# Attention and a quantised layer on one core: products with v paired in odd slots, the units placed anew

### What does this kernel compute?

```python
# B=16 batches of T=512 tokens, D=256, 16 heads of 16
def attn(x):
    q, k, v = (split_heads(x @ w + b) for w, b in (wq, wk, wv))
    q, k = rope(q, k)
    p = softmax(einsum('bhqd,bhkd->bhqk', q, k) * 0.25)
    return merge_heads(einsum('bhqk,bhkd->bhqd', p, v)) @ wo_w + wo_b
def ffn(x, rhs):              # lhs by row and rhs by column to int8
    return dot(quant(x), quant(rhs)) * scales
x = x + attn(layernorm(x))
x = x + ffn(layernorm(x), rhs)
```

### Which lines change?

The products with v are made for two key tiles at once, in odd slots only, and their first slot of a quad is one later; the copy of `y_acc` moves from the end of slot 4g+7 to the end of slot 4g+8. Place C goes away, and the units, the casts and the steps of other engines get new slots. At the start 84 small matmuls run before the first transposes, each of the two permuted weights has a semaphore of its own, and part of batch 0's norm moves from GpSimd to VectorE. At the end one copy of ScalarE moves behind the first half of the last norm.

```diff
-LOAD_X, LN1_STATS, LN1_APPLY = -37, -34, -30
+LOAD_X, LN1_STATS, LN1_APPLY = -37, -33, -30
 ROPE_Q, ROPE_K = -20, -17
-TAKE_PART = ((-17, -14), (-13, -12))
-REST = ((-15, -13), (-12, -12))
-STACK = ((-14, -13), (-12, -11), (-10, -10))
+TAKE_PART = ((-17, -15), (-13, -11))
+REST = ((-15, -13), (-12, -11))
+STACK = ((-15, -14), (-12, -10), (-11, -9))
 ROWMAX = -7
-GATHER, RECIP, PUT, SPREAD = (13, 20), (15, 23), (17, 24), (22, 25)
-SCALE_Y = 26
+GATHER, RECIP, PUT, SPREAD = (14, 21), (16, 24), (18, 25), (23, 26)
+SCALE_Y = 29
 PUT_MAX = -2
-LOAD_RES, ADD_BO = 29, 30
+LOAD_RES, ADD_BO = 28, 30
...
-A, C, E = range(3)
+A, E = range(2)
 UNITS = (
-    [("xT", 0, -25, A), ("xT", 1, -25, E)]
-    + [("q", 0, -24, E), ("q", 1, -22, A), ("q", 2, -21, A), ("q", 3, -20, E)]
-    + [("k", n, -19 + n, E) for n in range(4)]
-    + [("v", n, -13 + n, E) for n in range(4)]
+    [("xT", 0, -26, E), ("xT", 1, -25, E)]
+    + [("q", 0, -24, A), ("q", 1, -24, E), ("q", 2, -20, E), ("q", 3, -19, E)]
+    + [("k", 0, -18, A), ("k", 1, -18, E), ("k", 2, -17, E), ("k", 3, -16, A)]
+    + [("v", 0, -12, A), ("v", 1, -12, E), ("v", 2, -11, E), ("v", 3, -10, A)]
     + [("maxT", g, 4 * g - 3, A) for g in range(QUADS)]
-    + [("wo", 0, 33, E), ("wo", 1, 34, A), ("wo", 2, 34, E), ("wo", 3, 35, A)]
+    + [("wo", 0, 33, E), ("wo", 1, 34, A), ("wo", 2, 34, E), ("wo", 3, 35, E)]
     + [("xqT", 0, 41, E), ("ffn", 0, 42, E), ("ffn", 1, 43, E)]
 )
-RHS_UNITS = [("rhs", 0, 1, E), ("rhs", 1, 3, A), ("rhs", 2, 9, C)]
+RHS_UNITS = [("rhs", 0, 1, E), ("rhs", 1, 3, E), ("rhs", 2, 9, E)]
...
-NEXT_TO_LAST = {LOAD_RES: 12, ADD_BO: 15, LN2_REUSE: 27, LN2_FIRST: 28, LN2_SECOND: 29, LN2_APPLY: 30}
+NEXT_TO_LAST = {SCALE_Y: 27, LOAD_RES: 13, ADD_BO: 15, LN2_REUSE: 27, LN2_FIRST: 28, LN2_SECOND: 29, LN2_APPLY: 30}
...
+WARM_UPS = 84
...
 def quad_step(slot):
-    g, kt = divmod((slot - 4) % 16, 4)
-    return g, kt, 4 * g + 4 + kt
+
+    g, pair = divmod((slot - 5) % 16 // 2, 2)
+    return g, 2 * pair, 4 * g + 5 + 2 * pair
...
-            scale_and_shift(0, ln1_stats, mv1, ln1, ln1_rstd)
+            pool.wait_ge(first_var, 1)
+            nc.gpsimd.tensor_tensor(ln1[:, 1, :], ln1[:, 0, :], neg_half[:, :], ALU.pow).then_inc(first_rstd, 1)
...
                 for g in range(QUADS):
-                    b = batch_at(s, 4 * g + 7)
-                    if b is not None and s < END - 1:
+                    b = batch_at(s, 4 * g + 8)
+                    if b is not None:
                         wait(act, pv_done, 4 * b + g + 1)
                         wait(act, y_gathered, 16 * 5 * (2 * b + g // 2))
@@ -663,8 +669,6 @@
             def slot(s):
                 exp(s, 0)
-                if s % 4 == 0:
-                    unit(s - 1, E)
                 exp(s, 1)
                 unit(s, A)
                 take_parts(s, 0)
@@ -675,15 +679,10 @@
                     act.wait_ge(pv_done, 4 * LAST + 3)
                     act.wait_ge(y_scaled, LAST)
                     nc.scalar.copy(last_y[2], y_acc[:, :]).then_inc(y_moved, 1)
-                unit(s, C)
                 take_parts(s, 1)
                 exp(s, 3)
-                if s % 4 == 3:
-
-
-                    move_products(s)
-                else:
-                    unit(s, E)
+                unit(s, E)
+                move_products(s)
...
-            act.wait_ge(next_xq_turned, 1)
-            for k in range(KT):
-                last = nc.scalar.copy(xqT[:, k, :], shared[:, :].bitcast(BF16)[:, k * T:(k + 1) * T])
-            last.then_inc(next_xqT, 1)
...
+                if half == 0:
+
+
+                    act.wait_ge(next_xq_turned, 1)
+                    for k in range(KT):
+                        last = nc.scalar.copy(xqT[:, k, :], shared[:, :].bitcast(BF16)[:, k * T:(k + 1) * T])
+                    last.then_inc(next_xqT, 1)
...
-            dve.wait_ge(weights_loaded, 16 * 2)
-            for n, w in enumerate((wq_sb, wk_sb)):
+            dve.wait_ge(ln1_stats, 1)
+            nc.vector.tensor_scalar(ln1[:, 0, :], mv1[:, :, 1], EPS, 1.0, ALU.add, ALU.mult).then_inc(first_var, 1)
+
+            def permute(n, w):
+                dve.wait_ge(weights_loaded[n], 16)
                 for k in range(KT):
                     for half in range(2):
                         last = nc.vector.tensor_copy(
                             w[:, k, half, :].rearrange("p (d h) -> p d h", h=H),
                             w_raw[:, n, k, :].rearrange("p (h s d) -> p s d h", s=2, d=HALF)[:, half])
-            last.then_inc(wperm_made, 1)
-
-            dve.wait_ge(ln1_rstd, 4)
+                last.then_inc(wperm_made, 1)
+
+            permute(0, wq_sb)
+            dve.wait_ge(first_rstd, 1)
+            nc.vector.scalar_tensor_tensor(out=ln1[:, 3, :], in0=mv1[:, :, 0], scalar=-1.0, in1=ln1[:, 1, :],
+                                           op0=ALU.mult, op1=ALU.mult).then_inc(first_shift, 1)
+            dve.wait_ge(first_shift, 1)
             for n in range(TT):
                 nc.vector.tensor_scalar(xn[:, n, :], xn[:, n, :], ln1[:, 1, n:n + 1], ln1[:, 3, n:n + 1],
                                         ALU.mult, ALU.add).then_inc(first_ln, 1)
+            permute(1, wk_sb)
...
-                unit(s, C)
+                unit(s, E)
+                ln1_sums_of(s, 1)
+                quant_scale(batch_at(s, QUANT_MAX))
                 normalise_y(s)
-                ln1_sums_of(s, 1)
-                unit(s, E)
-                quant_scale(batch_at(s, QUANT_MAX))
...
+            for _ in range(WARM_UPS):
+                last = nc.tensor.matmul(shared[:, 0:P], ident16[:, :], ident16[:, :], start=True, stop=True)
...
-            pe.wait_ge(wperm_made, 1)
             pe.wait_ge(first_xnT_act, 1)
             for which, w in enumerate((wq_sb, wk_sb)):
+                pe.wait_ge(wperm_made, which + 1)
...
-            def products_with_v(s, late):
-                g, kt, offset = quad_step(s)
+            def products_with_v(s):
+                g, first, offset = quad_step(s)
                 b = batch_at(s, offset)
-                if b is None or late != (kt == 0):
+                if b is None or s % 2 == 0:
                     return
-                if kt < 2:
-
-                    wait(pe, exp_done, 64 * b + 16 * (g + 1) - (TT - 1 if kt == 0 else 0))
-                if kt == 0:
-
+                if first == 0:
+
+                    wait(pe, exp_done, 64 * b + 16 * (g + 1))
                     wait(pe, y_moved, 4 * b + g)
-                for j in range(4):
-                    h = 4 * g + j
-                    last = nc.tensor.matmul(y_acc[LANE * j:LANE * j + VW, :], v_ones[:, b % 2, kt, h, :],
-                                            probs[:, h % 8, kt, :], start=(kt == 0), stop=(kt == TT - 1))
-                if kt == TT - 1:
+                for kt in (first, first + 1):
+                    for j in range(4):
+                        h = 4 * g + j
+                        last = nc.tensor.matmul(y_acc[LANE * j:LANE * j + VW, :], v_ones[:, b % 2, kt, h, :],
+                                                probs[:, h % 8, kt, :], start=(kt == 0), stop=(kt == TT - 1))
+                if first == 2:
                     last.then_inc(pv_done, 1)
             def slot(s):
                 transposed_scores(s, 0)
                 row_scores(s, 0)
                 transposed_scores(s, 1)
-                products_with_v(s, False)
+                products_with_v(s)
                 unit(s, A)
-                if s % 4 == 0:
+                if s % 2 == 0 and UNIT_AT.get((s, A)) is None:
                     row_scores(s, 1)
@@ -1196,8 +1205,6 @@
                 else:
                     transposed_scores(s, 2)
                     row_scores(s, 1)
-                products_with_v(s, True)
-                unit(s, C)
                 transposed_scores(s, 3)
                 unit(s, E)
```

More of the change, by code:

```diff
@@ L226, in build @@
         ones16 = probs[:, 2, 1, 0:P].bitcast(BF16)
-        weights_loaded = sem("weights_loaded")
+        weights_loaded = [sem(f"weights_loaded{n}") for n in range(2)]
         rhs_loaded = sem("rhs_loaded")
@@ L232, in build @@
         first_x = [sem(f"first_x{n}") for n in range(TT)]
+        first_var = sem("first_var")
+        first_rstd = sem("first_rstd")
+        first_shift = sem("first_shift")
         first_ln = sem("first_ln")
@@ L448, in _, with scale_and_shift, normalise @@
             pool.wait_ge(consts_made, CONSTS)
-            def scale_and_shift(b, stats, mv, ln, steps):
+            def scale_and_shift(b, stats, mv, ln, steps, skipped):
                 wait(pool, stats, b + 1)
                 nc.gpsimd.tensor_scalar(ln[:, 0, :], mv[:, :, 1], EPS, 1.0, ALU.add, ALU.mult).then_inc(steps, 1)
-                wait(pool, steps, 4 * b + 1)
+                wait(pool, steps, 4 * (b - skipped) + 1)
                 nc.gpsimd.tensor_tensor(ln[:, 1, :], ln[:, 0, :], neg_half[:, :], ALU.pow).then_inc(steps, 1)
-                wait(pool, steps, 4 * b + 2)
```

(22 more changed lines are left out.)

### What did one profiled run look like?

How to read it: one execution, slowest core, us unless ns; L and a number is a source line. 1 busy time by engine, 2 the same in 40 slices (tenths; PEclk the granted TensorE clock), 3 DMA queues, 4 the chain that set the end, 5 groups by cost and what they waited for, 6 DMA issues and landing times.

```text
span 1101.2 us, 16409 instructions
## 1 busy us (share of the span) xinstructions
PE 1037.9 (94%) x5610; PEld 445.5 (40%) x5610; DVE 856.3 (78%) x1202; ACT 752.7 (68%) x1442; POOL 593.9 (54%) x651
## 2 busy tenths in 40 slices
PE   5479999999999999999999999999999999999995
PEld 2234333444444444444444344444444444442333
DVE  5596768788878877877887888787788878778856
ACT  1156777777677777767777776777777677777661
POOL 2371444738376573828557482855748285554141
PEclk9689999999999999999999999999999999999997
DMA  4312042332324233232423323242432323143011
GB/s 129 121 59 77 12 136 59 108 89 82 103 61 129 76 112 97 72 100 67 125 73 117 98 69 97 75 122 70 120 94 75 93 80 115 50 129 95 21 49 39
DMA packets 95077, 96.24 MB, mean 87 GB/s; under 512 B 15250, under 2 KB 90898, under 8 KB 94994
## 3 DMA queue, kind: packets, MB, share of 16 engines
q1 hardware_dynamic: 91682, 92.31, 28.9%
q10 hardware_dynamic: 3312, 2.89, 0.9%
HBM read 27.00 MB, written 8.88 MB: 33 GB/s over the span
## 4 chain that ended last, share of the span: by engine, by line
PE 86%; DVE 9%; POOL 2%; ACT 1%; issue 1%; DMA 0%; SPq 0%; DVEq 0%; POOLq 0%; ACTq 0%
PE y_acc L1180 21%; PE scoresT L1147 20%; PE scores L1162 19%; PE shared L1131 11%; PE shared L1122 10%; DVE rowmax L858 3%; PE shared L1092 2%; DVE yT L916 2%; PE shared L1088 1%; DVE f L841 1%; PE shared L1115 1%; PE scores L1235 1%; PE scores L1068 0%; DMA xn<-in_L_attn_x_dram 0%; ACT parts L580 0%
## 5 line engine op out<-in xcount | busy, mean ns | idle before, releaser
L858 DVE TENSOR_REDUCE rowmax<-scores 128x2 f32<-128x1024 f32 x512 | 615.9, 1218 | 151.4 <-PE scores L1162 149.2
L635 ACT ACTIVATE probs<-scoresT 128x512 f32<-128x512 f32 x1024 | 595.9, 603 | 145.8 <-PE scoresT L1147 130.0
L1147 PE MATMUL scoresT<-q_stack,k_stack 98*128 98x512 bf16 x1024 | 388.9, 383 | 6.4 <-ACT probs L635 5.2
L1162 PE MATMUL scores<-k_stack,q_stack 96*128 96x512 bf16 x1024 | 307.6, 382 | 7.9 <-DVE rowmax L858 7.9
L1180 PE MATMUL y_acc<-probs,v_ones 128*17 128x512 f32 x2016 | 265.3, 598 | 0.0
L1147 PEld LDWEIGHTS scoresT<-q_stack,k_stack 98*128 98x128 bf16 x1024 | 98.4, 97 | 207.6 <-ACT probs L635 142.1
L1162 PEld LDWEIGHTS scores<-k_stack,q_stack 96*128 96x128 bf16 x1024 | 98.3, 99 | 114.8 <-DVE rowmax L858 19.9
L518 POOL TENSOR_TENSOR f<-x,f 128x1024 f32<-128x1024 f32 x14 | 33.5, 2392 | 164.5 <-DVE f L841 164.5
L619 ACT ACTIVATE qk<-shared,bqk 128x256 f32<-128x256 f32 x120 | 57.1, 476 | 85.8 <-PE shared L1122 85.8
L504 POOL TENSOR_SCALAR f<-f,f_inv 128x256 f32<-128x256 f32 x56 | 25.7, 476 | 119.8 <-DVE f_inv L926 119.8
L649 ACT CAST parts<-qk 128x512 bf16<-128x512 f32 x120 | 74.3, 620 | 7.5 <-POOL qk L535 6.1
(11 more groups left out here) (156 smaller groups left out, 938.8 us busy)
## 6 DMA issues: line engine op xcount, KB each, us to landing
q_stack<-parts SPq DMA_DIRECT2D x192, 128.0 KB
k_stack<-parts SPq DMA_DIRECT2D x186, 128.0 KB
xn<-in_L_attn_x_dram SPq DMA_DIRECT2D x16, 512.0 KB, 4.0
y_raw<-y_quad SPq DMA_DIRECT2D x120, 64.0 KB
yT<-recips SPq DMA_DIRECT2D x30, 256.0 KB
x<-in_L_attn_x_dram SPq DMA_DIRECT2D x15, 512.0 KB, 4.2
out_dram<-f SPq DMA_DIRECT2D x14, 512.0 KB, 5.2
q_stack<-maxparts SPq DMA_DIRECT2D x128, 4.0 KB, 2.5
```

The costliest lines, as they stand in the source:

```text
L635: nc.scalar.activation(probs[:, h % 8, kt, :], scoresT[kt % 2][:, :], ACT.Exp, scale=SCALE).then_inc(exp_done, 1)
L858: nc.vector.tensor_reduce(rowmax[:, g % 2, col:col + 2], scores[pair][:, :, :], AX.X, ALU.max).then_inc(rowmax_done, 1)
L1147: nc.tensor.matmul(scoresT[kt % 2][:, :], k_stack[:, b % 2, h, kt * P:(kt + 1) * P], q_stack[:, b % 2, h, :], start=True, stop=True).then_ ...
L1162: last = nc.tensor.matmul(scores[pair][:, u, :], q_stack[0:ROWS, b % 2, h, qt * P:(qt + 1) * P], k_stack[0:ROWS, b % 2, h, :], start=True, ...
```

### How fast was the old version?

| what | value |
|---|---|
| median of 3 runs | 1104.13 us |
| the profiled execution: its own time | 1102.96 us |
| its span in the trace | 1101.2 us, granted clock 0.982 on average |
| TensorE (PE), VectorE (DVE), ScalarE (ACT), GpSimd (POOL) busy | 94%, 78%, 68%, 54% |
| the chain that ended last | PE 86%, DVE 9%, POOL 2%, ACT 1% |
| PE busy from 100 to 1000 us | 887.12 of 900 us, granted clock 1.00 |
| granted clock 30 to 40, 40 to 50, 50 to 60 us | 0.59, 0.50, 0.89 |
| first transposed scores of slot 0, last of slot 255 start | 64.13, about 1071.7 us |
| batch 0's norm on GpSimd, four small steps | 1.25, 1.03, 0.20, 0.20 us |

### What was expected?

The prediction took the order and joints of TensorE's own work, busy 887 of 900 us, to set the time. 1104 - 27 (joints) + 8 (waits) - 3 (start and end) = 1082 us, range 1070 to 1096.

### Faster or slower?

Change in run time: +2.2%.

The changed kernel took 1126.84 us (median of 4 runs, 1125.81 to 1129.65) against 1103.26 us before (4 runs, 1102.28 to 1104.85). The ratio is 1.0216 with a 95% interval of 1.0195 to 1.0237: slower by some 23.6 us, clear of the noise though the interval begins just under 2%, where 22 us less were forecast. The profiled execution has a span of 1126.0 us.

The account below looks back on a forecast made before the run.

Parts of the forecast that it names:

- the units do the same work elsewhere: In the slots: units moved to new places do the same work there; no time was put on the move.
- The saving at the joints: On TensorE between product blocks: a pair costs about 1.93 us, one block 1.07; each pair saves 0.21, in all 27 us.
- The waits that pairs bring: In even slots: 0.3 us in three of four quads, 14 us at worst; half, plus row-maxima waits, is 8 us.
- The start and the end: Outside the slots: warm-up work 1.8 us, shorter norm about 1 us, end 0.5 us, together 3 us less.
- the 1.8 us forecast for the warm-up: At the start: q projection took 5.36 us and k's 3.60 as the clock rose; warm-up work takes 1.8 us off.
- the 0.5 us forecast: At the end of the kernel: 0.5 us less.
- The other side that the prediction named: Even slots: ScalarE or VectorE falls behind, 128 pairs wait 0.3 us, 38 us against 30 saved, 1112 us; slower 0.08.

### Why was the prediction wrong?

**The main cause of the measured loss is the place of the first casts of q and above all of k.** The change casts k in slot -15 for -14 and finishes the q projection in slot -19 for -20. GpSimd rotates q and then k, six steps of 1.26 us or more each with an addition of 2.78 us between. ScalarE takes its work in order, so it waited 43.6 us in 28 waits between 100 and 1000 us (4.5 us before), the exponentials behind came late, and TensorE stood still; slot 1 of a batch took 6.6 us for 3.9. For k it is the cast that moved and not the rotation: counted from the start of slot 1 of a batch, k's rotation ended after 5.5 us in the changed kernel and after 5.8 us in the one before, but its cast now stands in slot 1. For q it is the rotation: its cast kept its slot, and its rotation ended 2.8 us into that slot, for 0.1 us in the kernel before. With the two casts alone put one slot later the changed kernel took 1107.35 us for 1126.84. The kernel before, given only an earlier cast of k and a later last unit of q, took 1188.08 us for 1103.89, some 15 us of it at the new place of the q unit. The Trainium skill, page "Trainium Architecture — The Big Picture", section "Inside one NeuronCore", says that each engine has its own instruction stream and that engines meet only through semaphores. The trace agrees and adds the price: what stands behind a waiting instruction waits too, here 1.62 us of TensorE for 2.03 us of ScalarE.

**The step that failed first** was "the units do the same work elsewhere", which put the new places at nothing. It took them as free, and looked at the length of each engine's work per slot, but at no chain across engines: q unit, ScalarE, GpSimd's rotation, cast. That chain, not any engine's load, has no slack. The trace of before shows it in these two rows:

```profile
518.89 1.28 POOL L535 TENSOR_TENSOR qk<-parts,qk 128x512 f32<-128x512 f32 x1
520.20 0.62 ACT L649 CAST parts<-qk 128x512 bf16<-128x512 f32 x1 [0.27 <-POOL qk L535]
```

The rotation of k ended at 520.17 in a slot that began at 518.26, and ScalarE, after 0.27 us of waiting, began the cast at 520.20; a slot earlier it had to wait for long.

**The saving at the joints was right.** A pair holds TensorE for 1.93 us where two single blocks hold it for 2.14 us, 27 us over 128 pairs, as forecast.

**The waits that pairs bring were mis-sized**: 8 us forecast, and this is the larger part of what the sum had wrong. With the casts later, pairs took 1107.35 us and single products 1095.07; the slots alone took 1009.5 and 998.8 us. Pairs thus cost 10.7 us net in the slots, and if the joints save 27, their waits take about 38 us (an estimate; the traces have TensorE idle for 34.7 and 4.8 us of the 900 us between 100 and 1000, which is some 33 us more over all the slots). In those 900 us TensorE waited 14.3 us at full `scoresT` banks, 9.5 us for the copy of `y_acc` and 7.8 us for `shared` behind a v unit with pairs, and 1.6 us at `scoresT` and none at the other two with single products. The copy stands at the end of an even slot: moved behind the second exponential, the kernel with pairs took 1097.55 us, 9.8 us less, and its slots 999.0 us, as many as with single products. The forecast saw this wait and its size, 0.3 us in three quads of four (with the copy moved, slots 1, 9 and 13 of a batch became 0.24 to 0.33 us shorter), and then counted half of it. It missed the rest: an even slot without products runs TensorE into full `scoresT` banks and a full `shared` bank. With the casts later, the time between two starts of TensorE, less nearly the shortest that the traces have for the same two kinds of matmul, gives 0.86 us a batch lost in slot 0, where ScalarE has casts and a copy beside four exponentials, 0.76 us in slot 4, where the second v unit waits for VectorE to read the first, and 0.2 us each in slots 10 and 12. No run took these away one by one, the copy apart.

**The start and the end** were to bring 3 us and brought none in the profiled execution of the changed kernel. The norm of batch 0 did come earlier: the q projection starts at 12.69 for 14.67 us. But it takes 5.40 us as before (5.36), its first matmuls again at the lower clock in spite of 84 warm-up matmuls that ended at 9.0 us, and slot 0 starts at 64.78 for 64.13 us. One execution doesn't settle it. The five other kernels with this start had a q projection of 5.40 us twice, 4.99 us once and 3.70 us twice; a row with 3.70 us, from the kernel with later casts and single products:

```profile
12.63 3.70 PE L1078 MATMUL scores<-xnT,wq_sb 128*128 128x512 f32 x8 [0.57 <-ACT xnT L577]
```

So the 1.8 us forecast for the warm-up came, as 1.7 us, in two executions of six. Slot 0 started between 62.7 and 64.8 us in these six, at 62.7 us with a slow projection as with a fast one, and at 64.1 and 67.4 us in the two executions with the old start, so how much the start gives stays open. At the end, the kernels with single products took 30.5 us from slot 255 on, 0.7 us less than before, near the 0.5 us forecast; with pairs it is 31.4 us, since slot 255 itself then holds a pair.

**The other side that the prediction named**, 1112 us by waits of 0.3 us for `y_acc` or a scores bank at every pair, is half of the story: the waits of the pairs came to about the 38 us that it gave them, at `scoresT` and `y_acc` as it said and at `shared`, which it didn't name. But the joints and the rest of the change paid for them. The casts, which it didn't see, made the difference.

The ledger by the time of the slots: with the casts later and single products, all the rest of the change took 998.8 us for 1005.8, 7.0 us less than before. In the trace of before TensorE waits 8.7 us between 100 and 1000 us for `shared` behind VectorE's `f`, and these waits are gone. Pairs with a late copy add 10.7 us, the early casts 20.3 us, together 1029.8 us. The forecast had 19 us less for 24 us more, and the 43 us between are some 30 us of pairs' waits and 20 us of casts, less 7 us of the rest, which it put at nothing. The early casts weren't run with single products under this order of units, so their share is that on top of pairs. So the change holds a better order of the units, which two places of other work hid.

### What carries over to other kernels?

When work is moved between slots, follow the chain through every engine that feeds it, and compare the end of the last producer with the time at which the in-order consumer gets there; an early place for a consumer holds up all that stands behind it, here 2.03 us of ScalarE and 1.62 us of TensorE once a batch. Joining blocks on the busiest engine saves its joints, but makes its work uneven: with readers only two buffers behind, the short stretches run into them, and what they lose there isn't given back in the long ones. Before such a change is given up or kept, try each moved constant alone: here one pair of numbers was worth 19.5 us and the place of one copy 9.8 us. And a gain at the start, where the clock changes from execution to execution, needs more than one profile of each kernel.

### What did the runs show of the hardware?

A short wait of TensorE can be followed by a fall of its clock. Windows of the changed kernel around another wait of TensorE, 1.61 us long, that ended at 659.73 (columns: window, length, then busy us and count of PE, PEld, DVE, ACT, POOL, granted clock, DMA share, GB/s):

```profile
655.00:661.00 6.00, 4.20 (x26) 1.67 (x19) 2.68 (x5) 2.70 (x6) 5.75 (x6) 1.00 0.12 38
661.70:665.00 3.30, 3.30 (x10) 1.81 (x9) 1.86 (x3) 1.26 (x3) 3.02 (x8) 0.50 0.50 150
665.00:671.00 6.00, 6.00 (x36) 2.69 (x35) 4.26 (x8) 4.04 (x8) 3.29 (x2) 1.00 0.16 51
```

With TensorE busy for 4.20 of 6 us, the granted clock then fell from 1.00 to 0.50, 2.4 to 1.2 GHz, for 3.3 us, and that batch took 66.7 us where its neighbours took 65.1. Of the 13 other waits at the same slot between 100 and 1000 us, 1.3 to 1.8 us long, only one, near 139 us, was followed by such a fall; what tells these two from the rest is not shown. With the casts one slot later the longest wait of TensorE for a `scoresT` bank was 0.7 us there, and the clock didn't fall. In the kernel before with the early cast, where the wait of TensorE was 2.92 us, the clock fell 11 times in that stretch, its mean from 100 to 1000 us was 0.97, and most batches took 68.3 to 70.7 us. Two windows of it, the whole stretch and the end of one such wait:

```profile
100.00:1000.00 900.00, 844.55 (x4465) 351.37 (x4464) 656.05 (x893) 604.98 (x1168) 489.76 (x522) 0.97 0.29 83
559.00:561.00 2.00, 1.70 (x4) 0.39 (x4) 0.10 (x1) 1.74 (x4) 1.83 (x3) 0.55 0.52 158
```

So a wait can cost more than its length. The Trainium skill, page "TensorE: Matmul & The Clock Gate", section "Loop structure matters more than you think", says that the loop nest decides whether matmuls stay at the higher clock. The traces agree in part: moving casts and units alone took the mean clock from 1.00 to 0.97, but of 14 like waits in the changed kernel only two were followed by a fall.
